# Ten selected tables instead of eleven, splits and one-hots as own steps, Gram in four parts

## The edit

Ten tables are selected and seventeen features looked up, in five groups of 3 or 4 per tile instead of four groups of 4. Units 0 to 3 are full, 4 to 9 are halves; units 0 to 6 come before the first Gram. Splits (`split`) and one-hots (`make`) become steps of the order, placed two or three units ahead of their use. VectorE makes two pieces in one instruction; ScalarE makes two pieces of every unit and finishes both with one instruction. A Gram has four parts with other steps between them. The ring of raw tables grows from 3 to 4, that of gathered rows shrinks from 7 groups to 6, the first load of ids is issued before the wait for `ids_sb`, and the ten matmuls of the step `warm` are dropped.

```diff
-NS = 11
+NS = 10
-FULL = 5
+FULL = 4
-ACT_PIECES = [2 if len(tables) == 1 else 1 for tables, _, _ in UNITS]
+ACT_PIECES = 2
-LOOKUP_GROUPS = [list(range(g, min(g + PER_BANK, NL))) for g in range(0, NL, PER_BANK)]
-NG = len(LOOKUP_GROUPS)
+NG = -(-NL // PER_BANK)
+LOOKUP_GROUPS = [list(range(g * NL // NG, (g + 1) * NL // NG)) for g in range(NG)]
+PARTS = 4
-ACT_RING = 3
-RAW_RING = 3
-ROWS_RING = 7
+ACT_RING = 2
+RAW_RING = 4
+ROWS_RING = 6
-KEEP_WARM = 10
-IDS_PIECES = [(0, 2, 0, None), (2, 6, 2, None), (6, 10, 6, None), (10, IDS_BLOCKS, 10, None),
+IDS_PIECES = [(0, 2, 0, None), (2, 4, 2, None), (4, 2 * FULL, 4, None), (2 * FULL, IDS_BLOCKS, 2 * FULL, None),
               (0, NS - FULL, IDS_BLOCKS, (NS - FULL) // 2 - 1)]
-UNIT_LOOKUPS = [1, 0, 1, 1, 1, 1, 1, 1]
+UNIT_LOOKUPS = [1, 0, 1, 1, 1, 1, 2]
...
+    def gram(t, *parts):
+        order.extend(("gram", t, part) for part in parts)
+    def split_for(u):
+        order.extend(("split", k) for k in range(NS) if FIRST_UNIT[k] == u)
+    def make(u):
+        order.append(("make", u))
+    make(0)
+    split_for(0)
+    split_for(1)
+    make(1)
+    split_for(2)
     for u in range(EARLY_UNITS):
+        split_for(u + 3)
         select(u)
+        if u + 2 <= EARLY_UNITS:
+            make(u + 2)
         transpose(UNIT_LOOKUPS[u])
-    steps(0, ("gram", 0))
-    select(8, 0, 4)
-    steps(0, ("gram", 1), ("pack",))
-    select(8, 4)
+    a, b, c = range(EARLY_UNITS, NU)
+    gram(0, 0)
+    select(a, 0, 2)
+    gram(0, 1)
+    select(a, 2, 4)
+    gram(0, 2)
+    select(a, 4, 6)
+    make(b)
+    gram(0, 3)
+    steps(0, ("pack",))
+    select(a, 6)
     transpose()
+    select(b)
     steps(0, ("features",))
...
+    transpose(len(lookups))
+    gram(3, 0)
+    steps(2, ("features",))
+    gram(3, 1)
+    steps(2, ("layer1", 0))
+    gram(3, 2)
+    steps(2, ("layer1", 1))
+    gram(3, 3)
+    steps(3, ("pack",))
     steps(2, ("layer2", 0), ("layer2", 1), ("layer3",))
-    transpose(len(lookups))
-    steps(3, ("gram", 0), ("gram", 1), ("pack",), ("warm",))
     steps(3, ("features",), ("layer1", 0), ("layer1", 1), ("layer2", 0), ("layer2", 1), ("layer3",))
...
             sp.dma_start(ids_sb[:, :, :], ids).then_inc(ids_in, 16)
+            load_ids(0)
             sp.wait_ge(ids_in, 16)
             load_table(0)
-            load_ids(0)
...
-            split_hi(0)
-            onehots_act(0)
-            split_hi(1)
             for step in SCHEDULE:
-                if step[0] == "select":
+                if step[0] == "split":
+                    split_hi(step[1])
+                elif step[0] == "make":
+                    onehots_act(step[1])
+                elif step[0] == "select":
                     _, u, first, last = step
                     if last == len(UNIT_PIECES[u]):
-                        if u + 1 < NU:
-                            onehots_act(u + 1)
-                        for k in range(2, NS):
-                            if FIRST_UNIT[k] == u + 2:
-                                split_hi(k)
                         read_selected(u)
...
-                for p in range(len(UNIT_PIECES[u]) - ACT_PIECES[u]):
+                for p in range(0, len(UNIT_PIECES[u]) - ACT_PIECES, 2):
...
-                    dve.tensor_tensor(onehot[:, n % ONEHOT_RING, :].rearrange("p (x s) -> p x s", s=count),
+                    dve.tensor_tensor(onehot[:, r:r + 2, :].rearrange("p r (x s) -> p (r x) s", s=count),
...
-                    for g in range(HALF):
+                    for g in range(first, first + HALF // 2):
```

More of the change, by code:

```diff
@@ L51 @@
 FIRST_PIECE = [sum(map(len, UNIT_PIECES[:u])) for u in range(NU + 1)]
-ACT_PIECES = [2 if len(tables) == 1 else 1 for tables, _, _ in UNITS]
[L54 to L60, removed]
+ACT_PIECES = 2
+DVE_PIECES = [FIRST_PIECE[u] + p for u in range(NU) for p in range(len(UNIT_PIECES[u]) - ACT_PIECES)]
+DISTANCES = [sum(ACT_PIECES * BATCH // count for *_, count in UNITS[:u]) for u in range(NU + 1)]
+FIRST_DVE = [FIRST_PIECE[u] - ACT_PIECES * u for u in range(NU + 1)]
 FIRST_UNIT = [min(u for u in range(NU) if k in UNITS[u][0]) for k in range(NS)]
@@ L134, in ids_at @@
     if k < FULL:
-        return (k + 1) // 2, 2 * k
+        return min(k, 2), 2 * k
     return (3, FULL + k) if first == 0 else (4, k - FULL)
-UNIT_LOOKUPS = [1, 0, 1, 1, 1, 1, 1, 1]
+UNIT_LOOKUPS = [1, 0, 1, 1, 1, 1, 2]
 def feature_rows():
@@ L170, in schedule @@
         transpose(UNIT_LOOKUPS[u])
-    steps(0, ("gram", 0))
-    select(8, 0, 4)
-    steps(0, ("gram", 1), ("pack",))
-    select(8, 4)
+    a, b, c = range(EARLY_UNITS, NU)
[9 more added lines that the diff above has]
+    select(a, 6)
     transpose()
+    select(b)
     steps(0, ("features",))
-    steps(1, ("gram", 0))
-    steps(0, ("layer1", 0))
-    steps(1, ("gram", 1), ("pack",))
@@ L180, in schedule @@
-    steps(0, ("layer1", 1))
+    transpose(2)
+    steps(0, ("layer1", 0), ("layer1", 1))
+    gram(1, 0)
+    steps(0, ("layer2", 0))
+    gram(1, 1)
+    steps(0, ("layer2", 1))
     transpose()
-    steps(0, ("layer2", 0), ("layer2", 1))
-    select(9, 0, 4)
+    gram(1, 2)
     steps(0, ("layer3",))
-    select(9, 4)
-    steps(1, ("features",))
-    transpose()
[L188 to L191, removed]
-    steps(1, ("layer3",))
@@ L193, in schedule @@
[L193 to L196, removed]
+    make(c)
+    gram(1, 3)
+    steps(1, ("pack",))
+    transpose()
+    select(c)
+    transpose(len(lookups) - NG)
+    steps(1, ("features",))
+    gram(2, 0)
+    steps(1, ("layer1", 0))
+    gram(2, 1)
+    steps(1, ("layer1", 1))
+    gram(2, 2)
+    transpose()
+    steps(1, ("layer2", 0))
+    gram(2, 3)
+    steps(2, ("pack",))
+    steps(1, ("layer2", 1))
@@ L197, in schedule @@
+    transpose()
+    steps(1, ("layer3",))
+    transpose(len(lookups))
[7 more added lines that the diff above has]
+    steps(3, ("pack",))
     steps(2, ("layer2", 0), ("layer2", 1), ("layer3",))
-    transpose(len(lookups))
-    steps(3, ("gram", 0), ("gram", 1), ("pack",), ("warm",))
     steps(3, ("features",), ("layer1", 0), ("layer1", 1), ("layer2", 0), ("layer2", 1), ("layer3",))
@@ L231, in tower @@
         onehot = sb("onehot", [P, ONEHOT_RING, BATCH], FP32R)
-        onehot_act = sb("onehot_act", [P, ACT_RING, BATCH], FP32R)
+        onehot_act = sb("onehot_act", [P, ACT_RING, ACT_PIECES * BATCH], FP32R)
         number_i = sb("number_i", [P, len(SIZES), MAX_CHUNKS], INT32)
@@ L405, in onehots_act @@
                 tables, first, count = UNITS[u]
+                r = u % ACT_RING
                 act.wait_ge(ids_all_in[ids_at(tables[-1], first)[0]], 16)
-                for p in range(len(UNIT_PIECES[u]) - ACT_PIECES[u], len(UNIT_PIECES[u])):
-                    k, c = UNIT_PIECES[u][p]
+                if u >= ACT_RING:
+                    act.wait_ge(piece_used, FIRST_PIECE[u - ACT_RING + 1])
+                for p in range(ACT_PIECES):
+                    k, c = UNIT_PIECES[u][p - ACT_PIECES]
                     size = SIZES.index(CHUNKS[k])
                     _, at = ids_at(k, first)
-                    a = FIRST_ACT[u] + p - (len(UNIT_PIECES[u]) - ACT_PIECES[u])
-                    if a >= ACT_RING:
-                        act.wait_ge(piece_used, ACT_MADE[a - ACT_RING] + 1)
                     for x in range(BATCH // count):
-                        act.activation(onehot_act[:, a % ACT_RING, x * count:(x + 1) * count],
+                        column = p * BATCH + x * count
+                        act.activation(onehot_act[:, r, column:column + count],
                                        ids_all[:, at * PART:at * PART + count], ACT.Abs,
                                        bias=minus[:, size, c + x:c + x + 1]).then_inc(distance_done, 1)
-                    act.wait_ge(distance_done, DISTANCES[a + 1])
-                    act.activation(onehot_act[:, a % ACT_RING, :], onehot_act[:, a % ACT_RING, :], ACT.Relu,
-                                   bias=1.0, scale=-1.0).then_inc(onehot_act_done, 1)
+                act.wait_ge(distance_done, DISTANCES[u + 1])
+                act.activation(onehot_act[:, r, :], onehot_act[:, r, :], ACT.Relu,
+                               bias=1.0, scale=-1.0).then_inc(onehot_act_done, 1)
             act.wait_ge(number_done, len(SIZES))
@@ L442, in _ @@
                 elif step[0] == "gram":
-                    _, t, half = step
-                    if half == 0:
+                    _, t, part = step
+                    if part == 1:
                         act.wait_ge(gram_full, 2 * t + 1)
@@ L493, in onehots @@
                     n = FIRST_DVE[u] + p
-                    x = BATCH // count
+                    x = 2 * BATCH // count
                     if n >= ONEHOT_RING:
-                        dve.wait_ge(piece_used, DVE_PIECES[n - ONEHOT_RING] + 1)
-                    dve.tensor_tensor(onehot[:, n % ONEHOT_RING, :].rearrange("p (x s) -> p x s", s=count),
```

(32 more changed lines are left out.)

## The program it belongs to

```python
e = stack([tbl_f[ids[:, f]] for f in range(27)], axis=1)   # (512, 27, 128)
z = einsum('bnd,bmd->bnm', e, e)[strict lower triangle]     # (512, 351)
h = concatenate([z, dense_ctx], axis=1)                     # (512, 367)
h = maximum(h @ W_top1 + b_top1, 0)                         # 512 wide
h = maximum(h @ W_top2 + b_top2, 0)                         # 256 wide
y = h @ W_top3                                              # (512, 1)
```

## The kernel as it stood

| what | value |
|---|---|
| median of 3 runs | 153.19 us (151.25 to 154.05) |
| profiled execution, its own time | 152.54 us |
| its span in the trace | 150.4 us |
| TensorE busy | 111.4 us (74%), mean granted clock 0.875 |
| VectorE busy | 77.3 us (51%) |
| ScalarE busy | 65.1 us (43%) |
| GpSimd busy | 73.5 us (49%), its last gather begins at 97.7 us |

### One profiled run, no edit

One profiled execution on the slowest core, in us unless ns is written; L12 is line 12 of the kernel. 1 busy time (PEld: TensorE's weight loads), 2 busy tenths in 40 slices (PEclk: granted clock), 3 DMA queues, 4 the chain that ended last, 5 costly groups with the idle time before them and its releaser, 6 DMA issues.

```text
span 150.4 us, 3690 instructions
## 1 busy us (share of the span) xinstructions
PE 111.4 (74%) x1608; PEld 96.9 (64%) x1608; DVE 77.3 (51%) x146; ACT 65.1 (43%) x112; POOL 73.5 (49%) x72
## 2 busy tenths in 40 slices
PE   5814993196393399959989799989974389658694
PEld 5703781174372378749978689889964279347592
DVE  0069912790972999899970997390000800006200
ACT  4266089706808934950734343543151114510131
POOL 4777778777877762785676297792000000000000
PEclk9996599569779659986999999999997869999869
DMA  1899984454651757911022001200000000000000
GB/s 20 202 385 351 342 327 146 92 182 131 208 171 55 184 188 179 371 40 57 21 53 57 17 22 39 57 17 17 0 4 4 0 4 0 0 4 4 0 0 1
DMA packets 6401, 14.87 MB, mean 99 GB/s; under 512 B 2417, under 2 KB 2929, under 8 KB 6386
## 3 DMA queue, kind: packets, MB, share of 16 engines
q1 hardware_dynamic: 4338, 10.45, 21.4%
q0 software_dynamic: 2048, 4.20, 9.9%
HBM read 14.64 MB, written 0.00 MB: 97 GB/s over the span
## 4 chain that ended last, share of the span: by engine, by line
PE 58%; ACT 15%; issue 11%; DVE 9%; DMA 5%; SPq 0%; DVEq 0%; ACTq 0%
PE picked L577 15%; PE picked L581 14%; PE mlp L633 10%; PE gram L607 8%; PE mlp L643 5%; ACT hi L378 5%; DMA ids_all<-in_ids_rows 4%; DVE square L536 4%; ACT embT L389 3%; ACT onehot_act L415 3%; DVE onehot L497 3%; PE rowsT L592 2%; PE mlp L623 1%; ACT embT L399 1%; DMA ids_sb<-in_ids 1%
## 5 line engine op out<-in xcount | busy, mean ns | idle before, releaser
L364 POOL DMA_INDIRECT rows_sb<-in_tbl,ids_sb x64 | 72.7, 1136 | 28.4 <-issue 18.3
L577 PE MATMUL picked<-onehot,hi 128*128 128x256 f32 (+1 forms) x120 | 42.4, 377 | 19.1 <-issue 16.1
L497 DVE TENSOR_TENSOR onehot<-ids_all,number_i 128x512 fp32r<-128x512 int32 x78 | 48.6, 691 | 7.6 <-DMA ids_all<-in_ids_rows 7.6
L581 PE MATMUL picked<-onehot,lo 128*128 128x256 f32 (+1 forms) x120 | 40.6, 361 | 3.2 <-DVE lo L482 3.2
L577 PEld LDWEIGHTS picked<-onehot,hi 128*128 128x128 f32 x120 | 26.6, 221 | 23.1 <-issue 17.4
L581 PEld LDWEIGHTS picked<-onehot,lo 128*128 128x128 f32 x120 | 26.6, 222 | 5.7 <-DVE lo L482 3.5
L482 DVE TENSOR_TENSOR lo<-raw,hi 128x1024 fp32r<-128x1024 f32 (+2 forms) x12 | 14.0, 1200 | 15.6 <-ACT hi L378 15.6
L415 ACT ACTIVATE onehot_act<-ids_all,minus 128x256 fp32r<-128x256 int32 (+1 forms) x22 | 12.5, 598 | 17.8 <-PE picked L581 16.6
L607 PE MATMUL gram<-embT 128*32 128x27 f32 x1024 | 12.2, 199 | 6.7 <-issue 6.5
L633 PE MATMUL mlp<-featsT,w_sb 128*128 128x128 f32 x96 | 15.3, 328 | 1.6 <-ACT featsT L456 1.6
L607 PEld LDWEIGHTS gram<-embT 128*32 128x32 f32 x1024 | 10.8, 114 | 8.5 <-issue 7.8
(11 more groups left out here) (31 smaller groups left out, 81.0 us busy)
## 6 DMA issues: line engine op xcount, KB each, us to landing
raw<-in_tbl SPq DMA_DIRECT2D x8, 512.0 KB, 3.7
raw<-in_tbl SPq DMA_DIRECT2D x3, 640.0 KB, 7.7
ids_all<-in_ids_rows SPq DMA_DIRECT2D x2, 768.0 KB, 5.4
rows_sb<-in_tbl,ids_sb POOLq DMA_INDIRECT x64, 3.4
ids_all<-in_ids_rows SPq DMA_DIRECT2D x2, 512.0 KB, 9.4
w_sb<-in_w SPq DMA_DIRECT2D x1, 768.0 KB, 5.7
w_sb<-in_w SPq DMA_DIRECT2D x1, 512.0 KB, 6.8
ids_all<-in_ids_rows SPq DMA_DIRECT2D x1, 256.0 KB, 5.8
```

The lines of the kernel that those rows point to most:

```text
L364: pool.indirect_dma_start(rows_sb[:, n % ROWS_RING, x, :], None, tables[f], bass.IndirectOffsetOnAxis(ap=ids_sb[:, t, f:f + 1], axis=0),). ...
L497: dve.tensor_tensor(onehot[:, n % ONEHOT_RING, :].rearrange("p (x s) -> p x s", s=count), ids_all[:, at * PART:at * PART + count].unsqueez ...
L577: pe.matmul(picked[:, u % 2, at:at + count], hi[:, table_columns(k, c, c + 1)], ones[:, x * count:(x + 1) * count], start=(c == 0), stop=F ...
L581: final = pe.matmul(picked[:, u % 2, at:at + count], lo[:, table_columns(k, c, c + 1)], ones[:, x * count:(x + 1) * count], start=False, s ...
```

## A guess before measuring

Bound up to 71.5 us by a ring of waits, not one engine; then TensorE nearly full to 110 us, later waiting for gathers and packing. Sum: 153.2 - 16 - 8 - 2 = 127 us, range 120 to 137 us.

## Timing with the edit

Faster: a run takes 12.2% less time than it did.

| | before | after |
|---|---|---|
| median | 152.38 us (4 runs, 151.25 to 154.05) | 133.6 us (4 runs, 133.26 to 133.98) |
| span of the profiled execution | 150.4 us | 131.5 us |
| first Gram begins | 76.7 us | 52.0 us |
| first Gram to the end | 73.7 us | 79.5 us |
| last gather begins | 97.7 us | 105.3 us |

The kernel is faster: ratio 0.8783, 95% interval 0.8714 to 0.8852. The two middle rows of the table are the result in short. The early stage gave 24.7 us, and the rest took 5.8 us back; 24.7 - 5.8 is the 18.9 us by which the span fell.

What follows compares the result with a forecast made beforehand.

Steps and rivals of the forecast that it cites:

- the mechanism that was forecast: Early units: taking splits and one-hots out of the waits between ScalarE and TensorE, and removing one full early unit.
- The early ring: Between two early units TensorE waits for ScalarE's last one-hots, table split, read-out and a wait; about 5.5 us idle.
- The 16 us: Early units: forecast saving, from an early end read at 71.5 us to one estimated near 55 us.
- The stage was to fall back on VectorE: Seven early units: 46 one-hots at 0.69 us and 11 splits at about 1.2 us, 45 us in all.
- a wait of 1.07 us: Between two early units: the first wait clearing after ScalarE's read-out, before TensorE begins the next unit.
- One gather more per tile: GpSimd: 68 gathers at 1.34 us end near 95 us, about when TensorE comes to them, so they do not bind.
- 8 us less: Late end: forecast saving from Gram split among other matmuls and from dropping the ten warming matmuls.
- the forecast's price: GpSimd: one gather costs (36.6 + 10.4)/35 = 1.34 us.
- Pairing one-hots: VectorE: a gain, within 5 us allowed together with the first one-hots' earlier ids.
- Gram in parts: Two late stretches: Gram pieces between other matmuls fill TensorE's idle time of 2.9 us and 4.1 us.
- Table 7 behind the second load of ids: Early units: its load waits until unit 2 is used, holding ScalarE and VectorE at its split; 3 us allowed.
- The strongest other way: In-order splits block reads, early units keep 10.5 us and 5.5 us stalls, gathers delayed: 155 us; chance of slower 0.02.

## Looking back

### Why the direction and the range were right, and the point too low

The forecast was 127 us, 120 to 137 us, and 133.6 us was measured. The direction came from the mechanism that was forecast; that the time still fell into the range is in part luck, since two errors of opposite sign met.

The main cause of the gain is that ScalarE's splits and one-hots, and VectorE's one-hots behind them, no longer form a ring with TensorE between early units. With the whole change but its number of tables (eleven, as before) the kernel took 135.5 us, against 152.2 us before the change; with ten tables in the old order it still took 143.3 to 148.8 us. With ScalarE's early order and its small ring put back, on a variant that takes 121.6 us, 149.8 us were measured (147.1 us at best) and the first Gram began at 80.1 instead of 51.1 us. The ring put back was tighter than the old one, so this shows the cause and not its exact share.

Point by point:

- **The early ring would go, and the stage would end near 55 us, 16 us earlier.** Right in kind, and 52.0 us is near 55 us; but the first Gram moved from 76.7 us, 24.7 us earlier. The 16 us were counted from 71.5 us, where the early stage was not over: TensorE worked on one more early unit without a pause until 76.2 us. The change with eleven tables shifted it by 18.0 us (to 58.7 us), ten tables in the old order by 9.8 us (to 66.9 us); the first one-hot began 4.4 us earlier (4.6 instead of 9.0 us), as the ids were asked for first. The stage was to fall back on VectorE; from 34.5 to 52 us VectorE was busy for 17.2 of 17.5 us, but ScalarE for 17.4 us and the chain runs through it, and slower, single one-hots on VectorE did not move the first Gram (51.1 us).
- **What the ring consisted of.** It was read from the chain as one-hots, split, read-out and a wait of 1.07 us. The timeline shows one-hots of ScalarE, split, VectorE's low part at 48.13 us, VectorE's one-hots at 50.41 us, TensorE at 51.19 us. The read-out is not in it, and TensorE stood still for 4.6 of the 5.5 us. The mistake cost nothing, as the change broke the true ring as well.
- **One gather more per tile would not bind; 68 gathers of 1.34 us would end near 95 us.** This is the step that failed: the price was read beside single one-hots and used for a kernel that makes them in pairs. In the changed kernel a gather and its gap took (105.33 - 2.89)/67 = 1.53 us and the last row landed at 107.8 us. GpSimd set the pace, TensorE waited 12.7 us for rows, and its granted clock was 0.66 and 0.60 of full speed in the stretches with those waits and 0.66 in the 11 us behind the second, so part of the time at the lower of its two levels (1.2 and 2.4 GHz). From the first Gram to the end it took 79.5 instead of 73.7 us, where 8 us less were forecast. With single one-hots in the changed kernel the forecast's price holds: a gather took 1.04 us and its gap 0.30 us, the last one began at 94.3 us, TensorE waited 2.1 us for rows, and the kernel took 121.6 us.
- **Pairing one-hots was booked as a gain, within 5 us for it and the earlier ids.** It cost 12.0 us. Beside pairs of 128x1024 a gather took 1.97 us; with the same one-hots made singly it took 0.94 us in the same stretch and the kernel took 121.6 instead of 133.6 us. Pairing did save VectorE time: 0.57 against 0.63 us for a piece (11.44/20 and 12.51/20), 3.4 us over 64 pieces, and none of it reached the end. The Trainium skill, "SBUF — State Buffer", section "Who interferes with whom", says that a VectorE instruction with two inputs in SBUF contends with a GpSimd instruction that reads SBUF. The trace agrees for the gather, which takes its ids from SBUF: one that begins during a one-hot ends 0.82 us after that one-hot's end. Single one-hots have two such inputs too, but two of them take 1.25 us, as long as an undisturbed gather with its gap (0.94 and 0.30 us), so the gathers fell into step and lost nothing; beside pairs, begun every 1.14 us, each gather with its gap took two pairs, 2.27 us (lines in the last section).
- **Gram in parts would fill late waits.** Right in kind. With single one-hots and the parts of each Gram put together again the kernel took 126.2 to 129.8 us instead of 121.6 us. In the changed kernel as it is, the gain does not show, because the waits for rows stand where the waits for Gram and packing stood. What dropping the ten warming matmuls did was not tried by itself.
- **Table 7 behind the second load of ids would cost about 3 us.** Borne out by the trace, though no run without it measured its cost: the load was issued at 26.28 us, behind the ids that wait for unit 2, ScalarE stood at the split for 6.1 us, and TensorE then stood idle for 3.9 us, from 32.1 to 36.05 us.
- **The strongest other way, 155 us by new blocking and delayed gathers.** The gathers were late, but not for the shorter ring of rows: GpSimd waited 0.6 us for its places. They were late because each of them was slower.

In spans, the miss is thus two errors of opposite sign. Up to the first Gram 18 us were forecast as saved (16, and 5 less 3 for ids, pairing and table 7) and 24.7 us were: 6.7 us too little, of which 5.2 us is the stage's end read at 71.5 instead of 76.7 us. From the first Gram on 8 us were forecast as saved and 5.8 us were lost: 13.8 us too much. The difference, 7.1 us, is the miss; between the forecast of 127 us and the median it is 6.6 us.

### What to carry to other kernels

When a ring of waits is broken, look next at the engine with the longest train of work, here GpSimd with its gathers: add up its instructions, at the durations that they will have beside the new neighbours, and see where the sum ends. A longer instruction on one engine can cost another engine more than it saves, so a merge of small instructions is judged by what runs beside it and has to wait for the end of one. Where the chain ends an idle stretch with "issue", read the timeline of the other engines: the true releaser here was the first one-hot of VectorE, 0.78 us before TensorE's start.

### What the runs showed of the hardware

An indirect gather of 128 rows kept GpSimd 0.94 us when VectorE was idle (only the first one of a run took longer, 1.10 us), and 0.94 to 0.98 us beside VectorE instructions with one input, copies and transposes of up to 2.0 us. One that began during a one-hot or a low part, which both have two inputs, ended 0.81 or 0.82 us after that instruction did. Over the eight traces this holds for 109 of the 110 gathers of up to 2.1 us that began with at least 0.13 us of such an instruction left. Two gathers of the changed kernel, each behind the VectorE work that ran when it began (start us, us, engine, line, what):

```profile
16.69 1.49 DVE L515 TENSOR_TENSOR lo<-raw,hi 128x1280 fp32r<-128x1280 f32 x1 [1.41 <-ACT hi L414]
17.65 1.34 POOL L400 DMA_INDIRECT rows_sb<-in_tbl,ids_sb  x1 [0.30 <-issue]
...
74.46 3.48 DVE L531 TENSOR_TENSOR onehot<-ids_all,number_i 128x1024 fp32r<-128x1024 int32 x3
75.39 3.38 POOL L400 DMA_INDIRECT rows_sb<-in_tbl,ids_sb  x1 [0.30 <-issue]
```

The low part ended at 18.18 us and the gather at 18.99 us. So pairs cost what they do through their length: the gather waits for the end of the pair that is running, and the next gather begins 0.07 us after another pair has begun. With single one-hots the gathers at 42.95 and 44.20 us began just as one of them did, and waited for none.

The second gather shows the rarer case. It let the end of two pairs pass and ended at 78.77 us, 0.83 us after the last of the three. Each kernel has one to three such gathers, of 3.2 to 5.1 us, with pairs and with single one-hots, and all 12 of them ended 0.82 or 0.83 us after the last one-hot of a train. Why these did not get in between two one-hots is open.
